# Attention: row sums and reciprocals carried by small transfers instead of TensorE, and every output projection in the next batch

## The chip, the cores and the metric

One core of one Trainium2 chip. The metric is the device time of one execution in microseconds (us); a verdict compares medians of several executions of both kernels on the same chip.

## The reference

A language-model tower of depth one over 8 batches of 1024 tokens, width 192. Only the first of its three parts matters here:

```python
h = take(table, x)                                   # (8, 1024, 192)
h = h + attention(layernorm(h), Wq, Wk, Wv, Wo)      # causal, 12 heads of 16
h = h + ffn(layernorm(h), ...)                       # channel attention, two of 8 experts
```

```python
scores = einsum('bhid,bhjd->bhij', q, k) * rsqrt(16)
scores = where(causal, scores, -inf)
attn = softmax(scores, axis=-1)
out = einsum('bhij,bhjd->bhid', attn, v)             # rows divided by their softmax sum
return einsum('bsd,od->bso', out, Wo)                # the output projection
```

## The kernel before

The first part runs from about 33 to 1118 us of the span; the channel attention and the experts follow, and the change doesn't touch them.

**Units.** The attention goes batch by batch, and in a batch by groups of GROUP = 4 heads, so there are 8 x 3 = 24 *units*. A unit has two *halves*: half 0 covers the queries 0 to 511 with 4 key tiles of 128, half 1 the queries 512 to 1023 with 8 key tiles. For each key tile and head there is one SCORE job: a matmul (L764) of 128 keys by up to 512 queries into one of two PSUM banks, and an Exp of ScalarE (L599) from there into `prob`. A SCORE job is one *slot*; half 0 has slots 0 to 15, half 1 slots 0 to 31. After the four slots of a key tile comes a VALUE job for the key tile before (L782): the product with `v`, whose 17th column is one, so that row 32h+16 of `o_ps` collects the softmax sum of head h. ScalarE copies `o_ps` to `on` (EVAC, L607) after the last VALUE of a half, which lies some slots into the next half.

**Jobs beside the slots.** Between the SCORE jobs of unit g other jobs are placed:

- MAX: for the *next* unit's queries, a bank of maxima. TensorE computes the scores again (L742, L747 for the mask), VectorE reduces them (L668). There are 11 in half 0 and 27 in half 1, and three PSUM banks (MAX_BANKS) between TensorE and VectorE. NEGATE and SHIFT turn the maxima into two more rows of `qs`, with a transpose, a copy of ScalarE (L592) and two small transfers issued by SyncE (L478).
- QK, PART and STACK: for the unit after the next. The projected queries and keys are split into bf16 parts (ScalarE, VectorE, GpSimd L538), and SyncE copies the parts into `qs` and `ks` with 12 transfers of 128 KB (L472), each to 16 partitions, in six pairs. All transfers of the attention, the gathering of tokens apart, go through SyncE's one queue, in the order of the job list.
- SUMS, SPREAD and NORM: for the half before. SUMS picks the four sum rows out of `on` and turns them by eight TensorE instructions (L790) into `side_ps`, VectorE takes the reciprocal (L684), SPREAD (ScalarE, L586) widens it to 128 columns, NORM turns it back by four transposes (L705) and VectorE multiplies `on` by it (L687). All stand in the job list at slots 6, 9 and 12 of both halves.
- OUT: the output projection of two tiles of 128 tokens, twelve TensorE instructions (L804) and an addition to `hid` by VectorE (L692). The pairs 0 and 1 stand in half 1 of the third unit of their batch at slots 17 and 23, the pairs 2 and 3 in half 1 of the first unit of the next batch.
- V, XT, STAT, LN: layer norm, transposes and values of the next batch (LN and XT in half 1 of the first unit, V in half 1 of the second).

**What sets the order.** `step` (L113) writes the list of a unit by hand: a job has a slot number and is put behind the SCORE and the MAX of that slot. Each engine walks through the same list and runs what belongs to it; semaphores with counts taken from the list connect them. `late` (L189) lets some jobs of ScalarE and VectorE run one or two SCORE jobs later. `tail_order` (L178) closes the attention after the last batch. The one PSUM bank `side_ps` serves SHIFT, SUMS, NORM and OUT in turn.

Of the kernel before, what the change touches and what calls it, by code (L numbers as in the profile page):

```python
# [6 lines left out]
HEADS, DH = 12, 16  # L7
P = 128
# [79 lines left out]
class Order:  # L88


    BANKED = {"QK": "prep", "V": "prep", "XT": "prep", "SHIFT": "side", "SUMS": "side", "NORM": "side", "OUT": "side"}
# [21 lines left out]
def step(o, g, maxi, prep, next_ln, outs):  # L113


    for half in range(NH):

        side = []
        if half == 0:
            if prep is not None:  # L120
                side += [(1, "QK", dict(g=prep, half=0)), (5, "PART", dict(g=prep, half=0)),
                         (5, "QK", dict(g=prep, half=1)), (9, "PART", dict(g=prep, half=1)),
                         (9, "STACK", dict(g=prep))]
            if g > 0 or outs:
                side += [(6, "SUMS", dict(g=(g - 1) % G, half=1)), (9, "SPREAD", {}), (12, "NORM", dict(g=(g - 1) % G, half=1))]
            side.append((3, "SHIFT", dict(g=g, half=1)))
            if next_ln:
                side += [(1 + 2 * i, "STAT", dict(i=i)) for i in range(TT)]
        else:
            side += [(6, "SUMS", dict(g=g, half=0)), (9, "SPREAD", {})]  # L130
            if maxi is not None:
                side.append((2, "SHIFT", dict(g=maxi, half=0)))
            side.append((12, "NORM", dict(g=g, half=0)))
            if prep is not None:
                side.append((28 if g == 1 else 4, "VALUES", dict(g=prep)))
            if next_ln:
# [7 lines left out]
            if g == G - 1:  # L144
                side += [(17 + 6 * i, "OUT", dict(pair=i, late=False)) for i in range(2)]
# [32 lines left out]
def tail_order():  # L178

    o = Order()  # L180
    o.add("SUMS", g=G - 1, half=1)
    o.add("SPREAD")
    o.add("NORM", g=G - 1, half=1)
# [24 lines left out]
def head_order():  # L208
# [9 lines left out]
    for g in range(2):  # L218
# [3 lines left out]
        o.add("STACK", g=g)  # L222
# [100 lines left out]
def build(nc, tok, table, wqk, wv, wo, wk2, wq2, wvT2, w2, r_w, r_b, fc_w, fc_b, pj_w, pj_b, ln, ln_cols, out):  # L323
# [10 lines left out]
    with whole:  # L334
# [27 lines left out]
        with attn:  # L362
# [29 lines left out]
            pick = sb("pick", [P, GROUP], f32)  # L392
            rsum = sb("rsum", [P, 4 * GROUP], f32)
            rsum_b = sb("rsum_b", [P, 4, GROUP, 32], f32)
# [28 lines left out]
            side_drained = sem("side_drained")  # L423
            sums_spread = sem("sums_spread")
            shifted = sem("shifted")
# [31 lines left out]
            def _(sp):  # L457
# [5 lines left out]
                def work(order, before, b):  # L463
                    for kind, w in order.jobs:
                        if kind == "STACK":

                            wait(sp, stacked, before("STACK", w, STACK_DMAS))

                            sp.wait_ge(part3_done, before("QK", w))
                            for s in range(SLOTS):  # L470
                                for dst, which, row in ((qs, Q_PARTS[s], 0), (ks, K_PARTS[s], P // 2)):
                                    sp.dma_start(dst[DH * s:DH * (s + 1), w["g"], :, :],  # L472
                                                 part[which][row:row + P // 2, w["g"] % 2, :]).then_inc(stacked, 16)
                        if kind == "SHIFT":

                            sp.wait_ge(side_drained, before("side", w, 1, 2))
                            for r in range(SHIFT):
                                sp.dma_start(qs[STACK + r:STACK + r + 1, w["g"], :, half_of(w)],  # L478
                                             shift_row[GROUP * r:GROUP * (r + 1), :]).then_inc(shifted, 16)

# [3 lines left out]
            def _(pool):  # L484
# [18 lines left out]
                pool.memset(pick[:, :], 0.0).then_inc(const_pool, 1)  # L503
# [7 lines left out]
                pool.affine_select(out=pick[:, :], in_=pick[:, :], compare_op=ALU.not_equal, fill=1.0, base=-DH,  # L511
                                   pattern=[[-32, GROUP]], channel_multiplier=1).then_inc(const_pool, 1)
# [50 lines left out]
            def _(act):  # L563
# [5 lines left out]
                def work(order, before, b):  # L569
                    for kind, w in late(order.jobs, {"XT": 1, "QK": 1, "SHIFT": 1, "EVAC": 1}):  # L570
# [3 lines left out]
                        if kind == "QK":  # L574

                            wait(act, stacked, before("STACK", w, STACK_DMAS, -STACK_DMAS * (w["g"] % 2)))
# [1115 lines left out]
```

## Time and profile before

| | us |
|---|---|
| median of 3 runs (lowest, highest) | 1911.95 (1907.33, 1918.75) |
| the profiled execution, its own time | 1918.06 |
| its span, first to last instruction | 1916.3 |
| TensorE matmul busy | 1729.3 (90%) |
| VectorE busy | 1068.4 (56%) |
| ScalarE busy | 897.5 (47%) |
| GpSimd busy | 447.1 (23%) |
| mean granted TensorE clock | 0.944 of full |

In the rows below PE is TensorE's matmuls, PEld its weight loads, DVE VectorE, ACT ScalarE, POOL GpSimd, and SPq SyncE's queue, with the time that issuing a transfer took. TensorE's matmuls are pipelined: each record has a tail that overlaps the next one, so the distance between starts says more than the duration. L12 is line 12 of the kernel before.

### The profile page before, as it was taken

The page shows a single profiled execution, that of the slowest core. Times are in us where ns is not written, and L with a number is a line of the kernel's source. Part 1 is how long each engine was busy: PE and PEld are TensorE (multiplying, and loading weights), DVE is VectorE, ACT ScalarE, POOL GpSimd, SP SyncE. Part 2 cuts the span into 40 slices and gives each one's busy share as a digit, 9 for nine tenths or more (in the row PEclk, how much of TensorE's full clock was granted, in tenths as well). Part 3 has the DMA queues.
Part 4 walks back from the last instruction along what each step waited for, and adds up shares of the span by engine and source line. Part 5 has one row for each costly group of instructions (what it writes and reads, how often), then busy time and mean ns, then how long its engine had stood idle before and what let it go on. Part 6 is the DMA issues. An engine that isn't in the chain of part 4 may idle for free. (4 is left out here: it accounts for less than half of the span.)

```text
span 1916.3 us, 29668 instructions
## 1 busy us (share of the span) xinstructions
PE 1729.3 (90%) x10878; PEld 1134.7 (59%) x10878; DVE 1068.4 (56%) x2263; ACT 897.5 (47%) x1921; POOL 447.1 (23%) x443
## 2 busy tenths in 40 slices
PE   4799999999999999999999859888599999999990
PEld 2344454444444544444444358888499999999990
DVE  4667766766777667767766246675522332323207
ACT  1166666666666665666666503332233434333320
POOL 3255311212212112122111132221112220222205
PEclk9689999999999999999999779897699999999995
DMA  3445432222234322222340000000222210222004
GB/s 59 65 71 80 70 40 35 34 34 35 34 48 47 40 34 35 34 35 35 48 48 7 1 14 1 1 1 1 71 62 63 62 50 12 62 62 62 1 1 131
DMA packets 59249, 77.87 MB, mean 41 GB/s; under 512 B 10386, under 2 KB 35348, under 8 KB 59124
## 3 DMA queue, kind: packets, MB, share of 16 engines
q1 hardware_dynamic: 56052, 69.92, 22.1%
q0 software_dynamic: 3072, 6.30, 1.6%
q8 instruction: 77, 1.26, 0.3%
q14 instruction: 48, 0.39, 0.1%
HBM read 31.75 MB, written 6.29 MB: 20 GB/s over the span
## 5 line engine op out<-in xcount | busy, mean ns | idle before, releaser
L599 ACT ACTIVATE prob<-score_ps 128x512 f32<-128x512 f32 (+3 forms) x1152 | 531.6, 490 | 371.7 <-PE score_ps L764 363.4
L668 DVE TENSOR_REDUCE maxima<-max_ps 128x1 f32<-128x512 f32 (+3 forms) x912 | 566.7, 654 | 212.5 <-PE max_ps L747 151.9
L764 PE MATMUL score_ps<-qs,ks 98*128 98x512 bf16 (+3 forms) x1152 | 364.4, 337 | 32.2 <-ACT prob L599 26.9
L742 PE MATMUL max_ps<-ks,qs 96*128 96x512 bf16 (+3 forms) x1152 | 356.9, 336 | 11.9 <-DMA ks<-part 10.4
L764 PEld LDWEIGHTS score_ps<-qs,ks 98*128 98x128 bf16 x1152 | 105.5, 101 | 341.0 <-ACT prob L599 247.3
L546 POOL TENSOR_SCALAR_AFFINE_SELECT prob<-prob 128x512 f32<-128x512 f32 x192 | 122.0, 635 | 720.5 <-ACT prob L599 720.4
L1602 PE MATMUL z_ps<-pj,act_h 128*128 128x192 f32 x1536 | 278.3, 326 | 0.0
L1391 ACT ACTIVATE act_h<-fc_ps,fcb 128x512 f32<-128x512 f32 x192 | 131.9, 687 | 312.3 <-PE fc_ps L1589 312.3
L1602 PEld LDWEIGHTS z_ps<-pj,act_h 128*128 128x128 f32 x1536 | 256.3, 189 | 13.0 <-issue 0.2
L782 PE MATMUL o_ps<-prob,v 128*17 128x512 f32 (+3 forms) x2304 | 247.9, 500 | 9.0 <-POOL prob L546 9.0
L1589 PE MATMUL fc_ps<-x1T,fc_high 128*128 128x512 f32 x576 | 223.0, 441 | 4.7 <-DVE fc_low L1465 4.7
L747 PE MATMUL max_ps<-mask,identb 128*128 128x128 bf16 x768 | 153.1, 224 | 0.0
L742 PEld LDWEIGHTS max_ps<-ks,qs 96*128 96x128 bf16 x1152 | 114.8, 100 | 63.8 <-issue 15.6
L1589 PE MATMUL fc_ps<-x1T,fc_low 128*128 128x512 f32 x384 | 152.1, 396 | 0.0
L1484 DVE TENSOR_TENSOR nrm<-z_ps,nrm 128x384 f32 (+1 forms) x32 | 17.8, 555 | 214.4 <-PE z_ps L1602 214.3
L1356 POOL TENSOR_TENSOR nrm<-nrm,ln_b 128x1536 f32 (+1 forms) x8 | 37.1, 4636 | 394.5 <-DVE row_stats L1489 394.5
L1589 PEld LDWEIGHTS fc_ps<-x1T,fc_high 128*128 128x128 f32 x576 | 105.3, 191 | 16.0 <-issue 5.2
L747 PEld LDWEIGHTS max_ps<-mask,identb 128*128 128x128 bf16 x768 | 77.2, 101 | 31.5 <-issue 1.3
L723 PE MATMUL prep_ps<-xT,wqk_sb 96*128 96x512 f32 x184 | 92.5, 627 | 0.0
L782 PEld LDWEIGHTS o_ps<-prob,v 128*17 128x17 f32 x2304 | 39.9, 95 | 81.7 <-ACT prob L599 39.3
L1460 DVE TENSOR_TENSOR x1T<-xt_ps,x1T 128x512 fp32r<-128x512 f32 (+1 forms) x32 | 21.9, 684 | 113.7 <-ACT x1T L1380 113.7
L1589 PEld LDWEIGHTS fc_ps<-x1T,fc_low 128*128 128x128 f32 x384 | 72.7, 189 | 18.2
(167 smaller groups left out, 1996.9 us busy)
## 6 DMA issues: line engine op xcount, KB each, us to landing
qs<-part SPq DMA_DIRECT2D x144, 128.0 KB
ks<-part SPq DMA_DIRECT2D x144, 128.0 KB
pj<-in_pj_w SPq DMA_DIRECT2D x16, 576.0 KB, 5.6
fc_raw<-in_fc_w SPq DMA_DIRECT2D x16, 384.0 KB, 3.4
fc_raw<-in_fc_w SPq DMA_DIRECT2D x32, 192.0 KB, 3.8
out_rows<-nrm SPq DMA_DIRECT2D x8, 768.0 KB, 3.9
qs<-shift_row SPq DMA_DIRECT2D x96, 4.0 KB
pjb<-in_pj_b SPq DMA_DIRECT2D x16, 96.0 KB, 5.9
```

Of the source, the lines that this page charges most:

```text
L546: pool.affine_select(out=tile, in_=tile, compare_op=ALU.is_ge, fill=0.0, base=0, pattern=[[0, GROUP], [1, P]], channel_multiplier=-1).then ...
L599: act.activation(prob[:, w["before"].get("BLOCK", 0) % PROBS, w["h"], c:HALF], score_ps[:, w["before"].get("SCORE", 0) % 2, c:HALF], ACT.E ...
L668: dve.tensor_reduce(maxima[:, w["t"], w["h"]:w["h"] + heads, w["c"]:w["c"] + 1].rearrange("p h c -> p (h c)"), max_ps[:, n % MAX_BANKS, 0: ...
L723: ins = pe.matmul(prep_bank(order, w), wqk_sb[:, w["g"], k, :], xT[:, k, half_of(w)], start=k == 0, stop=k == KT - 1)
L742: ins = pe.matmul(max_ps[:, n % MAX_BANKS, keys * i:keys * (i + 1)], qs[0:STACK, w["g"], w["h"] + i, P * w["t"]:P * (w["t"] + 1)], ks[0:ST ...
L747: ins = pe.matmul(max_ps[:, n % MAX_BANKS, keys * (i + 1) - P:keys * (i + 1)], identb[:, :], mask[:, :], start=False, stop=True)
L764: pe.matmul(score_ps[:, w["before"].get("SCORE", 0) % 2, c:HALF], ks[:, w["g"], w["h"], P * w["kt"]:P * (w["kt"] + 1)], qs[:, w["g"], w["h ...
L782: ins = pe.matmul(o_ps[32 * h:32 * h + VW, c:HALF], v[:, w["g"], w["kt"], h, :], prob[:, w["before"].get("VALUE", 0) % PROBS, h, c:HALF], ...
L1356: pool.tensor_tensor(rows, rows, ln_b[:, 2, :].unsqueeze(1).to_broadcast([P, TT, D]), ALU.mult).then_inc(finished, 1)
L1391: act.activation(act_h[:, i, :], fc_ps[:, n % FC_BANKS, :], ACT.Gelu_apprx_tanh, bias=fcb[:, batch.odd, i // FT, i % FT:i % FT + 1]).then_ ...
L1589: ins = pe.matmul(fc_ps[:, n % FC_BANKS, :], w[:, i // FT, k, columns], x1T[:, x, HALF * half:HALF * (half + 1)], start=step == 0, stop=st ...
L1602: ins = pe.matmul(z_ps[:, 2 * half + c // 2, D * (c % 2):D * (c % 2 + 1)], act_h[:, i, P * c:P * (c + 1)], pj[:, batch.odd, i // FT, i % F ...
```

## The change

- SUMS is now one transfer: the four sum rows of a half of `on` (4 x 512 numbers) go to `sums`, 128 partitions of 16 numbers. RECIP is VectorE's reciprocal of that, BACK one transfer that brings the result to four rows (`rsum_row`), and SPREAD four transfers that copy each row to 16 partitions of `rsum_b` (32 KB each). NORM is VectorE's product of `on` and `rsum_b`, both in SBUF. TensorE and ScalarE no longer take part, and SUMS and NORM no longer use `side_ps`.
- The slots: in half 0 SUMS 6, RECIP and BACK 10, SPREAD 14; in half 1 SUMS 6, RECIP and BACK 12, SPREAD 17. NORM comes in the next half or unit: of the unit before, half 0 at slot 4 of half 0, half 1 at slot 9 of half 1.
- STACK is divided into its six pairs of transfers: 0 to 2 at slots 11, 13 and 15 of half 0, 3 to 5 at slots 1, 5 and 9 of half 1. Only pair 0 waits on a semaphore.
- OUT of pairs 0 and 1 moves from half 1 of the third unit (slots 17 and 23) to half 0 of the first unit of the next batch (slots 8 and 12); for the last batch it goes to the tail. OUT waits for `normed`.

```diff
         if half == 0:
             if prep is not None:
                 side += [(1, "QK", dict(g=prep, half=0)), (5, "PART", dict(g=prep, half=0)),
                          (5, "QK", dict(g=prep, half=1)), (9, "PART", dict(g=prep, half=1)),
-                         (9, "STACK", dict(g=prep))]
+                         *((11 + 2 * s, "STACK", dict(g=prep, s=s)) for s in range(3))]
             if g > 0 or outs:
-                side += [(6, "SUMS", dict(g=(g - 1) % G, half=1)), (9, "SPREAD", {}), (12, "NORM", dict(g=(g - 1) % G, half=1))]
+                side += [(6, "SUMS", dict(g=(g - 1) % G, half=1)), (10, "RECIP", {}), (10, "BACK", {}), (14, "SPREAD", {}),
+                         (4, "NORM", dict(g=(g - 1) % G, half=0))]
             side.append((3, "SHIFT", dict(g=g, half=1)))
+            if g == 0 and outs:
+                side += [(8 + 4 * i, "OUT", dict(pair=i, late=True)) for i in range(2)]
...
         else:
-            side += [(6, "SUMS", dict(g=g, half=0)), (9, "SPREAD", {})]
+            side += [(6, "SUMS", dict(g=g, half=0)), (12, "RECIP", {}), (12, "BACK", {}), (17, "SPREAD", {})]
+            if g > 0 or outs:
+                side.append((9, "NORM", dict(g=(g - 1) % G, half=1)))
             if maxi is not None:
                 side.append((2, "SHIFT", dict(g=maxi, half=0)))
-            side.append((12, "NORM", dict(g=g, half=0)))
             if prep is not None:
                 side.append((28 if g == 1 else 4, "VALUES", dict(g=prep)))
+                side += [(1 + 4 * (s - 3), "STACK", dict(g=prep, s=s)) for s in range(3, SLOTS)]
...
-            if g == G - 1:
-                side += [(17 + 6 * i, "OUT", dict(pair=i, late=False)) for i in range(2)]
...
 def tail_order():
     o = Order()
+    o.add("NORM", g=G - 1, half=0)
     o.add("SUMS", g=G - 1, half=1)
+    o.add("RECIP")
+    o.add("BACK")
     o.add("SPREAD")
+    for i in range(2):
+        o.add("OUT", pair=i, late=True)
     o.add("NORM", g=G - 1, half=1)
...
             @block.sync
+                        if kind == "SUMS":
+                            sp.wait_ge(o_evacuated, before("EVAC", w, 1, 1))
+                            wait(sp, rsum_done, before("RECIP", w))
+                            sp.dma_start(sums[:, :], on[DH:P:32, w["g"], half_of(w)].rearrange("p (j e) -> p j e", j=32)).then_inc(sums_in, 16)
+                        if kind == "BACK":
+                            sp.wait_ge(rsum_done, before("RECIP", w))
+                            wait(sp, sums_spread, before("SPREAD", w, 16 * GROUP))
+                            sp.dma_start(rsum_row[:, :].rearrange("p (j e) -> p j e", j=32), rsum[:, :]).then_inc(rsum_back, 16)
+                        if kind == "SPREAD":
+                            sp.wait_ge(rsum_back, before("BACK", w, 16))
+                            wait(sp, normed, before("NORM", w))
+                            for h in range(GROUP):
+                                sp.dma_start(rsum_b[32 * h:32 * h + DH, :],
+                                             rsum_row[h:h + 1, :].unsqueeze(1).to_broadcast([1, DH, HALF])).then_inc(sums_spread, 16)
...
             @block.scalar
-                        if kind == "SPREAD":
-                            act.wait_ge(side_drained, before("side", w, 1, 1))
-                            act.activation(rsum_b[:, :, :, :], rsum[:, :].rearrange("p (t h) -> p t h", h=GROUP)
-                                           .unsqueeze(3).to_broadcast([P, 4, GROUP, 32]), ACT.Copy).then_inc(sums_spread, 1)
...
             @block.vector
-                        if kind == "SUMS":
-                            dve.wait_ge(side_filled, before("side", w, 1, 1))
-                            dve.reciprocal(rsum[:, :], side_ps[:, 0:4 * GROUP]).then_inc(side_drained, 1)
+                        if kind == "RECIP":
+                            dve.wait_ge(sums_in, before("SUMS", w, 16))
+                            wait(dve, rsum_back, before("BACK", w, 16))
+                            apart(dve)
+                            dve.reciprocal(rsum[:, :], sums[:, :]).then_inc(rsum_done, 1)
                         if kind == "NORM":
-                            dve.wait_ge(side_filled, before("side", w, 1, 1))
-                            dve.tensor_tensor(on[:, w["g"], half_of(w)], on[:, w["g"], half_of(w)], side_ps[:, :],
-                                              ALU.mult).then_inc(side_drained, 1)
+                            dve.wait_ge(sums_spread, before("SPREAD", w, 16 * GROUP))
+                            dve.tensor_tensor(on[:, w["g"], half_of(w)], on[:, w["g"], half_of(w)], rsum_b[:, :],
+                                              ALU.mult).then_inc(normed, 1)
...
             @block.tensor
-                        if kind == "SUMS":
-                            pe.wait_ge(o_evacuated, before("EVAC", w, 1, 1))
-                            for t in range(4):
-                                ins = pe.matmul(side_ps[:, GROUP * t:GROUP * (t + 1)], on[:, w["g"], HALF * w["half"] + P * t:HALF * w["half"] + P * (t + 1)],
-                                                pick[:, :], start=True, stop=True)
-                            ins.then_inc(side_filled, 1)
-                        if kind == "NORM":
-                            pe.wait_ge(sums_spread, before("NORM", w, 1, 1))
-                            for t in range(4):
-                                ins = transpose(side_ps[:, P * t:P * (t + 1)],
-                                                rsum_b[:, t, :, :].rearrange("p h c -> p (h c)"), ident[:, :])
-                            ins.then_inc(side_filled, 1)
                         if kind == "OUT":
+                            pe.wait_ge(normed, before("NORM", w))
```

## Rows read from the trace of the kernel before

**Rows 1.** Time windows, one unit: busy per engine, PEclk, DMA share, GB/s
```profile
568.90:611.30 42.40, 40.41 (x290) 19.28 (x289) 30.20 (x62) 26.26 (x59) 7.90 (x12) 1.00 0.33 38
```

**Rows 2.** Groups by line, then waits, both in 272 to 951 us
```profile
L599 ACT ACTIVATE prob<-score_ps 128x512 f32<-128x512 f32 (+2 forms) x762 | 353.6, 491 | 240.5 <-PE score_ps L764 235.0 <-issue 0.3
PEld max_ps L742 <- DVE maxima L668: 0.6, 4, 0.2
```

**Rows 3.** Timeline of TensorE in one unit: start, us, what
```profile
563.70 1.00 PE L790 MATMUL side_ps<-pick,on 128*128 128x4 f32 x8
564.57 0.32 PE L764 MATMUL score_ps<-qs,ks 98*128 98x384 bf16 x1
...
570.38 0.60 PE L764 MATMUL score_ps<-qs,ks 98*128 98x512 bf16 x2
...
574.40 0.39 PE L764 MATMUL score_ps<-qs,ks 98*128 98x512 bf16 x1
...
575.86 0.38 PE L764 MATMUL score_ps<-qs,ks 98*128 98x512 bf16 x1
...
577.38 0.60 PE L764 MATMUL score_ps<-qs,ks 98*128 98x512 bf16 x2
...
578.51 0.39 PE L764 MATMUL score_ps<-qs,ks 98*128 98x512 bf16 x1 [0.32 <-ACT prob L599]
...
580.65 0.39 PE L764 MATMUL score_ps<-qs,ks 98*128 98x512 bf16 x1
...
582.09 0.38 PE L764 MATMUL score_ps<-qs,ks 98*128 98x512 bf16 x1
```

**Rows 4.** Timeline of VectorE in half 1 of that unit
```profile
576.04 0.26 DVE L684 RECIPROCAL rsum<-side_ps 128x16 f32<-128x16 f32 x1 [0.16 <-PE side_ps L790]
...
582.02 0.68 DVE L687 TENSOR_TENSOR on<-on,side_ps 128x512 f32<-128x512 f32 x1
```

**Rows 5.** Timeline of SyncE's queue, the same unit
```profile
562.26 1.19 SPq L478 DMA_DIRECT2D qs<-shift_row  x2
568.90 0.62 SPq L472 DMA_DIRECT2D qs<-part  x1
```

**Rows 6.** Time windows around the transfers; DMA share and GB/s stand last
```profile
563.47:563.63 0.16, 0.16 (x3) 0.10 (x1) 0.00 (x0) 0.16 (x1) 0.00 (x0) 1.00 0.08 26
570.10:570.60 0.50, 0.50 (x9) 0.11 (x2) 0.50 (x2) 0.11 (x1) 0.23 (x1) 1.00 0.61 197
570.60:583.40 12.80, 12.13 (x87) 4.90 (x89) 9.89 (x19) 9.78 (x19) 0.97 (x2) 1.00 1.04 116
```

**Rows 7.** Time windows for the clock, and one wait of TensorE
```profile
112.00:1029.00 917.00, 886.24 (x6358) 435.66 (x6356) 648.18 (x1279) 582.18 (x1276) 219.77 (x288) 1.00 0.33 42
1025.20:1028.60 3.40, 2.52 (x27) 1.28 (x25) 2.55 (x5) 2.76 (x6) 0.63 (x1) 1.00 0.01 2
1028.60:1032.00 3.40, 3.40 (x20) 1.24 (x21) 0.82 (x2) 1.01 (x3) 0.63 (x1) 0.64 0.03 7
1070.00:1075.00 5.00, 4.42 (x24) 1.63 (x20) 0.69 (x1) 2.11 (x7) 0.84 (x2) 0.50 0.01 3
215.03 0.41 PE L782 MATMUL o_ps<-prob,v 128*17 128x128 f32 x8 [1.60 <-POOL prob L546]
```

**Rows 8.** Timeline of the tail of the attention
```profile
1103.53 0.60 ACT L607 ACTIVATE on<-o_ps 128x512 f32<-128x512 f32 x1 [1.75 <-PE o_ps L782]
...
1108.74 4.21 PE L804 MATMUL side_ps<-wo_sb,on 128*128 128x192 f32 x12 [0.78 <-DVE on L687]
...
1117.85 0.56 DVE L692 TENSOR_TENSOR hid<-side_ps,hid 128x384 f32<-128x384 f32 x1 [4.30 <-PE side_ps L804]
```

**Rows 9.** Timeline of TensorE at a projection
```profile
584.91 2.11 PE L804 MATMUL side_ps<-wo_sb,on 128*128 128x192 f32 x12
586.86 0.38 PE L764 MATMUL score_ps<-qs,ks 98*128 98x512 bf16 x1
```

**Rows 10.** DMA issues by line: KB each, median us to landing
```profile
ids<-in_tok SPq DMA_DIRECT2D x1, 32.0 KB, 1.8
```

More of the change, by code:

```diff
@@ L88 @@
 class Order:
-    BANKED = {"QK": "prep", "V": "prep", "XT": "prep", "SHIFT": "side", "SUMS": "side", "NORM": "side", "OUT": "side"}
+    BANKED = {"QK": "prep", "V": "prep", "XT": "prep", "SHIFT": "side", "OUT": "side"}
     def __init__(self):
@@ L221, in head_order @@
             o.add("PART", g=g, half=i)
-        o.add("STACK", g=g)
+        for s in range(SLOTS):
+            o.add("STACK", g=g, s=s)
         if g == 0:
@@ L391, in build @@
             identb = sb("identb", [P, P], bf16)
-            pick = sb("pick", [P, GROUP], f32)
-            rsum = sb("rsum", [P, 4 * GROUP], f32)
-            rsum_b = sb("rsum_b", [P, 4, GROUP, 32], f32)
+            sums = sb("sums", [P, HALF // 32], f32)
+            rsum = sb("rsum", [P, HALF // 32], f32)
+            rsum_row = sb("rsum_row", [GROUP, HALF], f32)
+            rsum_b = sb("rsum_b", [P, HALF], f32)
             on = sb("on", [P, G, N], f32)
@@ L423, in build @@
             side_drained = sem("side_drained")
+            sums_in = sem("sums_in")
+            rsum_done = sem("rsum_done")
+            rsum_back = sem("rsum_back")
             sums_spread = sem("sums_spread")
+            normed = sem("normed")
             shifted = sem("shifted")
@@ L465, in work @@
                         if kind == "STACK":
[L467 to L473, printed above, removed]
+                            s = w["s"]
+                            if s == 0:
+                                wait(sp, stacked, before("STACK", w, STACK_DMAS // SLOTS))
+                                sp.wait_ge(part3_done, before("QK", w))
+                            for dst, which, row in ((qs, Q_PARTS[s], 0), (ks, K_PARTS[s], P // 2)):
+                                sp.dma_start(dst[DH * s:DH * (s + 1), w["g"], :, :],
+                                             part[which][row:row + P // 2, w["g"] % 2, :]).then_inc(stacked, 16)
                         if kind == "SHIFT":
@@ L502, in _ @@
                 pool.memset(identb[:, :], 0.0).then_inc(const_pool, 1)
-                pool.memset(pick[:, :], 0.0).then_inc(const_pool, 1)
+                pool.memset(rsum_b[:, :], 0.0).then_inc(const_pool, 1)
                 pool.memset(mask[:, :], 0.0).then_inc(const_pool, 1)
@@ L509, in _ @@
                                        pattern=[[-1, P]], channel_multiplier=1).then_inc(const_pool, 1)
-                pool.affine_select(out=pick[:, :], in_=pick[:, :], compare_op=ALU.not_equal, fill=1.0, base=-DH,
-                                   pattern=[[-32, GROUP]], channel_multiplier=1).then_inc(const_pool, 1)
                 pool.affine_select(out=mask[:, :], in_=mask[:, :], compare_op=ALU.is_ge,
@@ L574, in work @@
                         if kind == "QK":
-                            wait(act, stacked, before("STACK", w, STACK_DMAS, -STACK_DMAS * (w["g"] % 2)))
+                            wait(act, stacked, before("STACK", w, STACK_DMAS // SLOTS, -STACK_DMAS * (w["g"] % 2)))
                             act.wait_ge(prep_filled, before("prep", w, 1, 1))
@@ L620, in _ @@
                 dve.wait_ge(const_dve, 4)
-                dve.wait_ge(const_pool, 9)
+                dve.wait_ge(const_pool, 8)
                 dve.wait_ge(weights_in, 16 * 3)
@@ L627, in work @@
                 def work(order, before, b):
-                    for kind, w in late(order.jobs, {"QK": 2, "V": 1, "SUMS": 1, "NORM": 1, "OUT": 1}):
+                    for kind, w in late(order.jobs, {"QK": 2, "V": 1, "OUT": 1}):
                         nb = 0 if order is HEAD else b + 1
@@ L699, in _ @@
                 pe.sem_inc(value_done, PROBS)
-                pe.wait_ge(const_pool, 9)
+                pe.wait_ge(const_pool, 8)
                 pe.wait_ge(const_dve, 4)
@@ L713, in work @@
                             wait(pe, prep_drained, before("prep", w, 1, 0 if order is HEAD else 1))
-                        if kind in ("SHIFT", "SUMS", "NORM", "OUT"):
+                        if kind in ("SHIFT", "OUT"):
                             pe.wait_ge(side_drained, before("side", w, 1, 1))
```

## The prediction

> **What bounds the kernel now.** I read the page's busy shares first, then the time windows of single units, then TensorE's timeline inside one unit, then SyncE's issues and the DMA rate beside them. One unit (a group of four heads of one batch; 24 in all) takes 42.4 us, and TensorE's records fill 40.4 us of it [rows 1]. That is not a solid bound, since records overlap. The timeline shows where TensorE really waits: a score matmul may start only when the Exp two scores back is done. In a run of plain slots two scores go out together and the third comes 1.13 us after the first (577.38 to 578.51, idle "<-ACT prob") [rows 3]. So each slot is set either by TensorE's work or by the pace of Exp, 0.49 us on average of all widths [rows 2] and about 0.54 us for 512 columns (just under half of those 1.13 us). VectorE is 71% busy [rows 1], and TensorE's loads for the maxima wait for it 0.6 us in 679 us [rows 2]. It must not stop for long, though: the maxima have three PSUM banks, so TensorE runs at most three MAX jobs ahead of it.
>
> **Work removed.** In half 1 of a unit the SUMS matmuls push the next score from about 0.54 us (Exp's pace) to 1.46 us (574.40 to 575.86): 0.92 us go. The four NORM transposes stand in 580.65 to 582.09, 1.44 us for two slots, which becomes the 1.13 us of the plain pattern: 0.31 us go [rows 3]. Half 0 has the same two jobs among narrower scores: SUMS holds 563.70 to 564.57, 0.87 us, nearly all of it TensorE's own work; of NORM I count 0.25 us, a little less than in half 1, since it saves the same transposes. The sum is 2.35 us per unit, times 24 units 56 us. ScalarE's SPREAD copy (0.63 us in 48 places) goes too; it lay beside VALUE matmuls, so I cost it at nothing, at most 0.3 us in a few units. VectorE's NORM reads SBUF instead of PSUM and stays near 0.69 us [rows 4]; the reciprocal stays at 0.25 us.
>
> **What SyncE's queue now carries.** Everything depends on this. STACK issues 12 transfers of 128 KB, 0.6 us each, from 568.90, 1.5 us before half 1 (which starts at 570.38) [rows 3, 5]. They are served more slowly than issued: the DMA engines are full from 570.6 to 583.4 at 116 GB/s [rows 6], 1.1 us per transfer. New transfers stand in the same queue, in list order: BACK, STACK 0 and 1, SPREAD (4 transfers of 32 KB), STACK 2 and 3, SHIFT, STACK 4, SUMS, STACK 5, BACK, SPREAD. VectorE waits for two of these landings: NORM at slot 9 of half 1 (for the SPREAD of half 0), and RECIP at slot 12 of half 1 (for SUMS). Behind a waiting VectorE stand the maxima, the V copies, and through the three banks TensorE.
>
> The price of SPREAD is the unknown. Its four transfers read one partition each and write 16. Lower bound: the stack transfers, which also write 16 partitions, run at 116 GB/s, giving 1.1 us for 128 KB. Upper bound: the shift-row transfer, whose source is 4 neighbouring partitions, shows 26 GB/s while nothing else moves [rows 6], giving 5.0 us. I take 5.0 us, because 16 engines reading one partition are nearer to the shift row than to the stack's 64 source partitions. If four source partitions were served side by side there, one partition could be no faster than that.
>
> The Trainium skill, page "SBUF — State Buffer", section "Door 1: The DMA port swizzle", says that bandwidth follows the number of ports that the partitions reach, with partitions 0 to 3 on one port (27.6 GB/s measured there) and 0 to 15 on four (104 GB/s). This trace agrees with both levels, 26 and 116 GB/s [rows 6]. By the rule an estimate for SPREAD is 4.8 us; if only the destination counted it would be 1.1 us.
>
> **The waits in half 1**, in us after its start, for a unit g=2 (no V, no LN). STACK now starts at -1.2, since the removed transposes shorten what is left of half 0 behind it. The first data move 1.2 to 1.3 us after an issue (562.26 in rows 5 against 563.47 in rows 6). STACK 0 and 1 are through at 4.4, SPREAD at 9.4. NORM would be reached at 7.6 (slot 9 starts at 7.2 in the trace, less SUMS' 0.92, plus the MAX of that slot and its reduce); it ends at 10.2 and holds TensorE 0.8 us at the fourth MAX behind it. STACK 2 to 4 then take 6.6 us to 16.0 and SUMS lands at 16.4. VectorE reaches RECIP at 12.1 (in the trace the NORM of that slot starts at 11.6 [rows 4]). TensorE fills three banks (slots 13 to 15), comes to the MAX of slot 17 at 14.0 and can go on only after landing, reciprocal and one 0.69 us reduce, at 17.3: 3.2 us. Together 4.0 us. A unit g=1 has V in half 1 (1.3 us more TensorE work ahead of RECIP), but V's next matmul needs a copy that VectorE has behind RECIP: 15.1 to 17.3, 2.2 us. In g=0, half 0 has the moved projections and half 1 has LN, so STACK starts 1.8 us earlier relative to half 1 and VectorE comes later: 1.5 us. STACK runs in 8, 7 and 7 such units: 12 + 15 + 28 = 55 us. In half 0 the sums are issued on an empty queue and need about 1.8 us, as the ids transfer did [rows 10], before a RECIP four slots later; no wait.
>
> **The clock.** From 112 to 1029 us the granted clock is full [rows 7]. It fell after TensorE's records thinned to 2.52 of 3.40 us (1025.2 to 1028.6): the next window shows 0.64 [rows 7]. TensorE standing still for 1.5 to 3.2 us leaves as little or less. A mean of 0.64 over 3.4 us is 2.4 us at half speed, and some of it lies behind the window: I take 3.4 us per fall, half of it lost where TensorE sets the pace, say 1.5 us. I count 16 falls in 22 units, 24 us. Lower bound: nothing, since TensorE idled 1.60 us before 215.03 and the clock held [rows 7]; upper bound in the rivals.
>
> **Projections.** An OUT holds TensorE 1.95 us (584.91 to 586.86) [rows 9], in unit g=2 half 1 before, in g=0 half 0 after; both places are full of TensorE work. Removing two saves 3.4 us in each of 8 units, adding two costs 3.5 us in 7: 27 less 24.5. In the tail the old chain from ScalarE's last copy to the last add is 1103.53 to 1118.41. New: two OUTs at half clock, 4.2 us each, start at once, and beside them run SUMS 2.1, RECIP 0.3, BACK 2.1, four SPREAD issues and their landing 4 us, NORM 0.7; then OUT 2 and 3 at 4.9 each: it ends near 1123, 4.5 us later [rows 8]. Net +2, or nothing against the extra saving in the last, slow-clock unit. I count 0.
>
> **Sum.** -56 + 55 + 24 + 0 = +23 us on the execution's own 1918.06 us (span 1916.3). The three timed runs have a median of 1911.95, 0.3% below the profiled execution, so the forecast is 1935 us.
>
> **Rivals.**
> *A, SPREAD is hidden (faster).* Place: the same four transfers. If they are served at 116 GB/s, 1.1 us, NORM never waits and SUMS lands at 13.0; only g=2 still holds TensorE, 1.4 us in 7 units (10 us), with some 4 falls of the clock (6 us). -56 + 16 = -40: 1872 us. For it: the burst at 570.1 reaches 197 GB/s, so writes can be buffered. Against: 26 GB/s on the shift row [rows 6]. It decides below about 3.6 us for the four: waits and falls grow from 16 to 79 us between 1.1 and 5.0 us, and 56 is met there. Chance 0.20.
> *B, the waits come but the clock holds.* -56 + 55: 1911 us, no change. For it: the clock ignored the wait before 215.03; the maxima catch up after a wait. Against: rows 7. Chance 0.18.
> *C, the falls last longer.* In the last unit the clock stays at 0.50 through 1070 to 1075 [rows 7]; if each of the 16 falls lasts 6.8 instead of 3.4 us, another 24 us: 1959 us and up. Chance 0.12.
> *Forecast*, 1920 to 1950: chance 0.50.
>
> Within 0.5% is what a measurement of this kernel can't tell from no change (1902 to 1922). Faster: A and a third of B, 0.26. Same: the rest of B and a little of the forecast, 0.17. Slower: 0.57. The forecast's own range is 1915 to 1958; the full range, down into A and up over most of C, is 1876 to 1966.
>
> **What the new profile would show.** Right: VectorE's RECIP and NORM idle before them "<-DMA sums" and "<-DMA rsum_b", 3 to 4 us long in half 1 of g=2 and nearly nothing in half 0; TensorE's MAX waiting "<-DVE maxima" (0.6 us in the interior now) for 50 us in sum; the DMA rate dipping to some 27 GB/s for 5 us inside each stack; half-clock slices in the interior; SUMS and NORM gone from TensorE and half 0 about 1.1 us shorter. Wrong: SPREAD's packets passing in about 1 us; RECIP not waiting; interior clock 1.00 throughout; or a unit that loses more than 2.6 us, which would mean that ScalarE's copy or the side bank had been the limit.

## The result: 1932.19 us, 1.1% slower

The changed kernel takes 1932.19 us (median of 5 runs, 1930.35 to 1939.17) against 1911.95 us (1907.33 to 1919.13) for five runs of the kernel before on the same chip: a ratio of 1.0107, 95% interval 1.0078 to 1.0137. Its profiled execution took 1930.35 us with a span of 1928.6 us. The forecast was 1935 us. The total is close, but three of its four terms are not the ones that were measured. That they nearly cancel is luck, and which did what could be told only from the runs below.

In the changed kernel L789 is the score matmul, L767 and L772 the maxima, L691 their reduction, L709 RECIP, L712 NORM, L816 OUT, L498 SUMS, L503 BACK, L509 SPREAD. The first view is the page:

```profile
PE 1680.0 (87%) x10302; PEld 1057.3 (55%) x10302; DVE 1067.8 (55%) x2263; ACT 872.7 (45%) x1873; POOL 447.3 (23%) x442
...
rsum_b<-rsum_row SPq DMA_DIRECT2D x192, 32.0 KB, 4.2
```

The second is the waits of all engines in 212 to 1020 us (in total us, times, longest us):

```profile
DVE rsum L709 <- DMA sums<-on: 73.9, 18, 5.8
PEld max_ps L767 <- DVE maxima L691: 46.0, 39, 5.0
PE max_ps L767 <- DVE maxima L691: 30.3, 12, 4.5
DVE on L712 <- DMA rsum_b<-rsum_row: 2.8, 6, 0.8
```

TensorE has 49 us less to do than before (1680.0 against 1729.3 busy), and the kernel is longer. The new wait is RECIP's, for the sums: 73.9 us in 18 places, of up to 5.8 us. NORM's wait, the other one, is next to nothing. Behind VectorE stands TensorE with its loads for the maxima, 46.0 us in these 808 us where it was 0.6 in 679 [rows 2] (the lines PEld and PE overlap and don't add).

One batch in the windows of its six halves (us, busy per engine with counts, granted clock, DMA share, GB/s), in the order g=0, g=1, g=2, and after them the interior, the first window of [rows 7]:

```profile
474.20:490.50 16.30, 16.12 (x113) 9.48 (x110) 11.12 (x30) 9.28 (x22) 4.19 (x6) 1.00 0.07 19
490.50:519.60 29.10, 26.84 (x192) 12.79 (x188) 21.54 (x47) 17.97 (x38) 5.01 (x7) 1.00 0.62 57
519.60:532.50 12.90, 12.60 (x96) 5.70 (x92) 9.61 (x20) 9.12 (x22) 4.82 (x6) 1.00 0.02 3
532.50:561.80 29.30, 27.01 (x185) 12.28 (x182) 19.59 (x36) 16.44 (x34) 3.13 (x6) 1.00 0.66 65
561.80:574.70 12.90, 12.60 (x96) 5.67 (x92) 9.62 (x20) 9.12 (x22) 4.78 (x7) 1.00 0.01 2
574.70:604.40 29.70, 24.28 (x161) 7.43 (x158) 19.11 (x35) 16.23 (x34) 3.73 (x6) 0.89 0.65 64
...
112.00:1029.00 917.00, 836.92 (x5679) 370.84 (x5679) 630.92 (x1248) 546.78 (x1203) 216.51 (x283) 0.97 0.45 49
```

Half 0 of g=1 and g=2 takes 12.9 us; before, the same slots took 14.0. Half 1 of g=2 has lost two projections and still takes 29.7 us, with TensorE busy for 24.28 of them and a mean clock of 0.89; of that half the timelines of SyncE, ScalarE, VectorE and TensorE:

```profile
576.13 2.45 SPq L509 DMA_DIRECT2D rsum_b<-rsum_row  x4
...
584.25 0.61 SPq L486 DMA_DIRECT2D qs<-part  x1
584.90 0.62 SPq L486 DMA_DIRECT2D ks<-part  x1
585.62 0.60 SPq L498 DMA_DIRECT2D sums<-on  x1
586.27 0.56 SPq L486 DMA_DIRECT2D qs<-part  x1
586.87 0.59 SPq L486 DMA_DIRECT2D ks<-part  x1
...
578.58 0.58 ACT L630 ACTIVATE on<-o_ps 128x512 f32<-128x512 f32 x1
...
583.17 0.69 DVE L712 TENSOR_TENSOR on<-on,rsum_b 128x512 f32<-128x512 f32 x1 [0.40 <-DMA rsum_b<-rsum_row]
...
590.92 0.25 DVE L709 RECIPROCAL rsum<-sums 128x16 f32<-128x16 f32 x1 [4.96 <-DMA sums<-on]
...
591.77 0.61 PE L767 MATMUL max_ps<-ks,qs 96*128 96x512 bf16 x1 [3.51 <-DVE maxima L691]
```

ScalarE has `on` ready at 579.16. SyncE, which issues one transfer after another from 573.52 on, comes to the sums 6.5 us later, at 585.62, and VectorE sees them at 590.92, after another 5.3 us; TensorE, three banks ahead, stands still for 3.51 us, and its clock is half from 590.1 to 596.9 us. The matmul of 512 columns then takes 0.61 us instead of 0.38.

### The profile page after: what moved, and what is told of

Its sections match the earlier page's. It is cut to its first block and busy times, and to the rows that moved or that the text cites. A ratio compares the mean times of both kernels' runs of the same rounds, so it can differ in the third digit from the quotient of the medians.

```text
span 1928.6 us, 28879 instructions
## 1 busy us (share of the span) xinstructions
PE 1680.0 (87%) x10302; PEld 1057.3 (55%) x10302; DVE 1067.8 (55%) x2263; ACT 872.7 (45%) x1873; POOL 447.3 (23%) x442
## 5 line engine op out<-in xcount | busy, mean ns | idle before, releaser
L691 DVE TENSOR_REDUCE maxima<-max_ps 128x1 f32<-128x512 f32 (+3 forms) x912 | 568.2, 655 | 171.5 <-PE max_ps L772 124.0
L789 PE MATMUL score_ps<-qs,ks 98*128 98x512 bf16 (+3 forms) x1152 | 371.9, 345 | 41.7 <-ACT prob L622 35.8
L767 PE MATMUL max_ps<-ks,qs 96*128 96x512 bf16 (+3 forms) x1152 | 364.6, 342 | 46.9 <-DVE maxima L691 36.4
L789 PEld LDWEIGHTS score_ps<-qs,ks 98*128 98x128 bf16 x1152 | 101.5, 98 | 379.9 <-ACT prob L622 278.7
L807 PE MATMUL o_ps<-prob,v 128*17 128x512 f32 (+3 forms) x2304 | 255.0, 514 | 12.3 <-POOL prob L574 12.3
L767 PEld LDWEIGHTS max_ps<-ks,qs 96*128 96x128 bf16 x1152 | 115.9, 101 | 107.0 <-DVE maxima L691 67.5
L772 PE MATMUL max_ps<-mask,identb 128*128 128x128 bf16 x768 | 155.0, 227 | 0.0
L772 PEld LDWEIGHTS max_ps<-mask,identb 128*128 128x128 bf16 x768 | 78.3, 102 | 32.9 <-issue 4.5
L1472 DVE TENSOR_TENSOR x1T<-xt_ps,x1T 128x512 fp32r<-128x512 f32 (+1 forms) x32 | 21.9, 684 | 114.3 <-ACT x1T L1392 114.3
```

Of the source, the lines that this page charges most:

```text
L691: dve.tensor_reduce(maxima[:, w["t"], w["h"]:w["h"] + heads, w["c"]:w["c"] + 1].rearrange("p h c -> p (h c)"), max_ps[:, n % MAX_BANKS, 0: ...
L767: ins = pe.matmul(max_ps[:, n % MAX_BANKS, keys * i:keys * (i + 1)], qs[0:STACK, w["g"], w["h"] + i, P * w["t"]:P * (w["t"] + 1)], ks[0:ST ...
L772: ins = pe.matmul(max_ps[:, n % MAX_BANKS, keys * (i + 1) - P:keys * (i + 1)], identb[:, :], mask[:, :], start=False, stop=True)
L789: pe.matmul(score_ps[:, w["before"].get("SCORE", 0) % 2, c:HALF], ks[:, w["g"], w["h"], P * w["kt"]:P * (w["kt"] + 1)], qs[:, w["g"], w["h ...
L807: ins = pe.matmul(o_ps[32 * h:32 * h + VW, c:HALF], v[:, w["g"], w["kt"], h, :], prob[:, w["before"].get("VALUE", 0) % PROBS, h, c:HALF], ...
```

## The experiments

All times are medians; a ratio is to runs of the kernel before on the same chip in the same series (medians 1908.08 for numbers 1, 3, 6 and 7, 1911.83 for 2, 4, 8 and 9, 1911.88 for 5; differences across series are uncertain by these 4 us). "Tail" is from the last score to the last add: 17.2 us in the kernel before, 21.9 in the changed one.

**1. All landings out of the stack's way.** The changed kernel with this edit:

```diff
-            side += [..., (12, "RECIP", {}), (12, "BACK", {}), (17, "SPREAD", {})]
+            side += [..., (22, "RECIP", {}), (22, "BACK", {}), (26, "SPREAD", {})]
-                side.append((9, "NORM", dict(g=(g - 1) % G, half=1)))
+                side.append((14, "NORM", dict(g=(g - 1) % G, half=1)))
```

> Only slots are moved: in half 1 RECIP and BACK go from slot 12 to 22, SPREAD from 17 to 26, NORM from 9 to 14. Transfers and their order are the same. Theory (VectorE's waits for the two landings, and through the three PSUM banks TensorE's, ate the gain): both waits vanish, 56 us less than before, 1850 to 1872 us, clock full in the interior. Rival (the work taken from TensorE was not worth 56 us, because Exp sets the pace anyway): no better than 1895 us although VectorE no longer waits.

Measured 1878.39 us, ratio 0.9851 (0.9818 to 0.9884). The waits and what hangs on them are worth 54 us, and the kernel is faster than the one before; it is 6 us above the top of the expected window, since the removed work brings less than counted (below).

**2. RECIP alone.** Only the first of these two edits; NORM stays at slot 9.

> Only RECIP, BACK and SPREAD of half 1 are moved (12, 12, 17 to 22, 22, 26); NORM stays at slot 9, where it can wait for the SPREAD of half 0. Theory of the prediction (NORM's wait holds TensorE 0.8 us in g=2 only): 0 to 8 us above the kernel with NORM at 14, which took 1878; 1878 to 1886 us. Rival (the landing of SPREAD is as late as that of the sums, so NORM's wait matters as much as RECIP's): 1895 us or more.

Measured 1874.88 us (1874.04 to 1878.31), ratio 0.9817 (0.9786 to 0.9848). NORM's wait costs nothing: by the ratios the two kernels are equal, and the time is 3 us below the expected window. This is the fastest kernel of the study, 1.8% below the one before. Its interior has no wait for the sums at all, and from 215 us, where a fall that began at 208 ends, to 1020 us the clock is full; its halves, in the same order as above:

```profile
333.90:350.20 16.30, 16.12 (x113) 9.47 (x110) 11.13 (x29) 9.27 (x22) 4.22 (x6) 1.00 0.18 20
350.20:377.90 27.70, 26.70 (x193) 12.85 (x190) 21.56 (x48) 17.97 (x38) 5.02 (x8) 1.00 0.63 59
...
390.80:418.50 27.70, 26.71 (x185) 12.29 (x182) 19.65 (x37) 16.42 (x34) 3.13 (x6) 1.00 0.60 65
418.50:431.40 12.90, 12.60 (x97) 5.67 (x93) 9.62 (x20) 9.11 (x22) 4.78 (x7) 1.00 0.20 9
431.40:455.60 24.20, 21.94 (x161) 6.91 (x158) 19.12 (x35) 16.00 (x34) 3.71 (x6) 1.00 0.72 76
...
212.00:1020.00 808.00, 772.47 (x5398) 347.83 (x5396) 597.73 (x1190) 514.52 (x1137) 166.29 (x228) 1.00 0.46 46
```

Its only line of waits between the maxima and TensorE's loads in that stretch:

```profile
PEld max_ps L767 <- DVE maxima L691: 6.3, 19, 0.3
```

Half by half against the changed kernel this gives the price of the waits with their falls of the clock: 29.1 less 27.7 is 1.4 us in g=0, 29.3 less 27.7 is 1.6 us in g=1, 29.7 less 24.2 is 5.5 us in g=2.

**3. An eighth of SPREAD's bytes.** The changed kernel with SPREAD cut to 64 of 512 columns (the quotients of the other columns are left out):

```diff
-                sp.dma_start(rsum_b[32 * h:32 * h + DH, :],
-                             rsum_row[h:h + 1, :].unsqueeze(1).to_broadcast([1, DH, HALF])).then_inc(sums_spread, 16)
+                sp.dma_start(rsum_b[32 * h:32 * h + DH, 0:64],
+                             rsum_row[h:h + 1, 0:64].unsqueeze(1).to_broadcast([1, DH, 64])).then_inc(sums_spread, 16)
```

> SPREAD copies only the first 64 of the 512 columns (the products of the other columns are wrong); the number, order and places of the transfers are the same. Theory (the bytes read from one partition are the price, 5 us for the four transfers): the sums land some 4 us earlier, NORM never waits, RECIP waits under 3 us and in g=2 alone for long; 1865 to 1885 us, what rival A of the prediction gives. Rival (the number of transfers and SyncE's issues delay the sums): within 8 us of the changed kernel's 1932.

Measured 1898.11 us (1889.67 to 1898.95), ratio 0.9934 (0.9912 to 0.9955): 34 of the 54 us go, more than the rival allows and fewer than the theory wanted. SPREAD's bytes are the larger part of the price, but RECIP is still late. First two windows of half 1 in a unit g=2 (its four SPREAD issues, and the stack behind them), then the timelines of SyncE and VectorE there:

```profile
563.00:567.00 4.00, 3.63 (x33) 1.25 (x31) 3.50 (x6) 3.60 (x7) 0.00 (x0) 1.00 0.21 47
567.00:573.00 6.00, 5.68 (x37) 1.71 (x37) 3.24 (x6) 4.16 (x8) 0.00 (x0) 1.00 0.89 127
```

```profile
563.62 2.45 SPq L509 DMA_DIRECT2D rsum_b<-rsum_row  x4
...
571.42 0.60 SPq L498 DMA_DIRECT2D sums<-on  x1
572.07 0.56 SPq L486 DMA_DIRECT2D qs<-part  x1
...
576.55 0.25 DVE L709 RECIPROCAL rsum<-sums 128x16 f32<-128x16 f32 x1 [4.58 <-DMA sums<-on]
```

The four issues alone take 2.45 us of SyncE, in which the DMA engines are little used (share 0.21) and the rest of the stack is put off. And the sums, issued at 571.42, are used at 576.55, 5.1 us later, where it was 5.3 with the full bytes ahead of them. What stands *behind* them in the queue is the sixth pair of the stack.

**4. The last pair behind.** The changed kernel with the sixth STACK pair at slot 14 instead of 9, so that it is issued after BACK:

```diff
-                side += [(1 + 4 * (s - 3), "STACK", dict(g=prep, s=s)) for s in range(3, SLOTS)]
+                side += [(1 + 4 * (s - 3) + 5 * (s == 5), "STACK", dict(g=prep, s=s)) for s in range(3, SLOTS)]
```

> The changed kernel with the sixth pair of the stack transfers issued at slot 14 instead of 9, behind BACK. In the trace the sums' packets are through at 588.3 us but VectorE gets its signal at 590.9, when the data of the sixth pair, issued behind them, are through too. Theory (the signal of the sums stands behind writes of transfers that were issued later): the sums land 1.5 to 2.5 us earlier, the wait of RECIP in g=2 falls from 5.0 to about 3 us, 15 to 30 us less than the changed kernel, 1900 to 1917 us. Rival (the signal waits only for what was issued before it): RECIP's wait stays at 5 us, 1928 to 1936 us.

Measured 1905.16 us (1902.22 to 1912.19), ratio 0.9970 (0.9953 to 0.9988), 27 us less than the changed kernel. The views are SyncE's and VectorE's timelines in a unit g=2, and the waits of 212 to 1020 us:

```profile
576.05 0.60 SPq L498 DMA_DIRECT2D sums<-on  x1
580.57 0.57 SPq L503 DMA_DIRECT2D rsum_row<-rsum  x1
581.19 0.58 SPq L486 DMA_DIRECT2D qs<-part  x1
...
580.29 0.25 DVE L709 RECIPROCAL rsum<-sums 128x16 f32<-128x16 f32 x1 [3.86 <-DMA sums<-on]
```

```profile
DVE rsum L709 <- DMA sums<-on: 56.7, 19, 4.3
```

RECIP waits 3.9 us, where the theory had about 3. From issue to RECIP it is now 4.2 us instead of 5.3. Nothing ahead of the sums was changed, and their issue lies 6.4 us behind the end of ScalarE's copy as before (6.5), so a transfer issued later did delay them. In the changed kernel the packets that carry the sums (64 bytes each) are through at about 588.4 us, 2.5 us before RECIP; here at 579.0, 1.3 us before it. The pair issued behind them in the changed kernel has packets running until 591.3, so RECIP, at 590.9, did not wait for all of that pair.

The Trainium skill, page "DMA: Bandwidth & Descriptors", section "Queues, rings and completion order", says that the semaphore's increment is a write that lands only after every *earlier* write of its DMA engine. That may be part of it, since the fifth pair was issued ahead of the sums; that 1.1 us also goes when only a *later* pair is taken away is what this run shows beside it. Whether that pair's writes get ahead of the increment, or only slow the fifth pair's, no run here tells.

**5. Both.** Edits 3 and 4 in one kernel.

> The changed kernel with both part measures at once: each SPREAD transfer carries 64 of its 512 columns (the other columns of rsum_b are not written, so the quotients are not formed), and the sixth STACK pair stands at slot 14 instead of 9. Alone the first took 34 us off the changed kernel and the second 27 us; moving RECIP, BACK and SPREAD out of the stack's way took 54 to 57. Theory (the wait of RECIP is made of two delays in a row, SPREAD's bytes ahead of the sums and one transfer behind them): together they leave RECIP a wait of under 2 us in g=2 and give 1874 to 1886 us, a ratio of 0.980 to 0.987 to the kernel before. Rival (what is late is the start of the sums' issue, since SyncE's queue runs in list order behind the 12 STACK issues at 1.1 us each): RECIP still waits 3 to 4 us in g=2, and the time stays at 1890 to 1900 us.

Measured 1879.98 us (1877.17 to 1884.29), ratio 0.9852 (0.9818 to 0.9887): 52 of the 54 to 57 us. The time is the theory's. The wait is in part the rival's: RECIP waits 3.5 and 3.3 us in two of the six units g=2 between 212 and 1020 us, 1.8 to 2.2 us in the other four. VectorE's timeline in one of each kind, with SyncE's issue of the second, then the waits and a window:

```profile
321.05 0.25 DVE L709 RECIPROCAL rsum<-sums 128x16 f32<-128x16 f32 x1 [3.49 <-DMA sums<-on]
...
439.22 0.58 SPq L498 DMA_DIRECT2D sums<-on  x1
443.08 0.25 DVE L709 RECIPROCAL rsum<-sums 128x16 f32<-128x16 f32 x1 [1.83 <-DMA sums<-on]
```

```profile
DVE rsum L709 <- DMA sums<-on: 24.4, 19, 3.5
PEld max_ps L767 <- DVE maxima L691: 19.1, 36, 2.5
```

```profile
212.00:1020.00 808.00, 768.79 (x5371) 345.62 (x5373) 594.92 (x1185) 514.25 (x1133) 166.19 (x227) 1.00 0.25 40
```

What parts the two kinds is when SyncE comes to the sums: 6.2 us after `on` is ready in the two with the long wait, 4.8 in the three with 1.8 or 1.9 us. So the late issue, the rival's cause, is there beside the theory's two. The three banks of maxima cover some 1.4 us of a wait (in the changed kernel RECIP waited 4.96 us and TensorE 3.51), and the clock doesn't fall in these units. What is over counts in full: half 1 takes 24.5 or 24.6 us where RECIP waits 1.8 or 1.9, and 26.0 or 26.2 where it waits 3.3 or 3.5, against 24.2 without a wait. In the changed kernel 5 us cost 5.5, with the clock.

**6. The clock by itself.** The changed kernel with twelve matmuls of 512 columns whose result nobody reads, for TensorE at slot 16 of half 1 in g=2, which reach it where it waits (their code is left out here):

```diff
+            if g == 2 and prep is not None:
+                side.append((16, "FILL", {}))
```

> The changed kernel with twelve extra matmuls of 512 columns (bf16, into the free side bank, result unused, 2.6 us) at slot 16 of half 1 in each unit g=2, where TensorE stands still for 3.4 us. Theory (the clock falls after that wait and a fall costs 1.5 us or more): the extra work is hidden by the wait, the falls in g=2 vanish, 8 to 20 us less than the changed kernel, 1912 to 1924 us. Rival B (the clock's falls cost nothing): 1930 to 1936 us. If the filler isn't hidden: up to 18 us more, 1950 us.

Measured 1927.62 us (1922.37 to 1928.45), ratio 1.0097 (1.0068 to 1.0127), above the window. In g=2 the experiment did what it should: no fall there, and half 1 takes 27.5 instead of 29.7 us although work was added. So this fall of 6.8 us costs some 2.2 us, and the wait alone 3.3 us of the 5.5; in the two units where the changed kernel's fall lasts 3.4 us the same difference is 1.7 and 1.3 us. The kernel has three falls of 3.4 us elsewhere instead (375.5, 935.3 and 1020.6 us), in units where the changed kernel has none. The attention ends 8.7 us earlier (1127.2 against 1135.9 us), but the part behind it, the same in both, takes 5.9 us longer. In the total it is inconclusive.

**7 and 8. The projections alone.** The kernel before with nothing but OUT moved, first at slots 8 and 12 of half 0, then at 8 and 14:

```diff
+            if g == 0 and outs:
+                side += [(8 + 4 * i, "OUT", dict(pair=i, late=True)) for i in range(2)]    # then 6 * i
...
-            if g == G - 1:
-                side += [(17 + 6 * i, "OUT", dict(pair=i, late=False)) for i in range(2)]
...
 def tail_order():
+    for i in range(2):
+        o.add("OUT", pair=i, late=True)
```

> The kernel before with the move of the projections alone (pairs 0 and 1 to slots 8 and 12 of half 0 of the next batch, the last ones in the tail). Theory: 3.4 us less in eight units, 3.5 us more in seven, the tail some 8 us longer at most: 1908 to 1918 us. Rival (half 0 is too full, the projections collide there with the side bank): over 1925 us.

> The kernel before with the moved projections at slots 8 and 14 instead of 8 and 12. With 12, slot 12 took 3.71 us, where NORM and the projection stand one behind the other and share the side bank. Theory (that collision, 1.2 us in each of seven units, is a thing of the old NORM, and beside it the move costs only the tail and the last batch, 6 to 8 us): ratio to before 1.003 to 1.007, 1914 to 1921 us. Rival (the move itself costs 20 us, in the changed kernel too): 1926 us or more.

Measured 1929.23 us, ratio 1.0111 (1.0073 to 1.0149), 11 us above the expected window and where the rival had it; and 1922.30 us (1920.19 to 1930.04), ratio 1.0068 (1.0034 to 1.0102), a time just past the window's end of 1921 and a ratio inside its own. TensorE in half 0 of g=0, with slots 8 and 12:

```profile
487.89 0.63 PE L707 MATMUL side_ps<-ident,rsum_b 128*128 128x128 f32 x4
...
489.45 2.22 PE L806 MATMUL side_ps<-wo_sb,on 128*128 128x192 f32 x12 [0.93 <-DVE on L689]
```

NORM and OUT share slot 12 and `side_ps`, and OUT waits 0.93 us for the bank. With 14 that goes (half 0 of 18.2 instead of 18.8 us), yet the move still costs about 10 us in the medians: g=0 takes 4.2 us more and g=2 3.4 less (half 1 of 25.1 instead of 28.5), together 0.8 more per batch, and the tail grows by 5.9. In the changed kernel NORM has left the bank, and g=0 takes only 3.4 us more there (16.3 against 12.9 in the halves without OUT).

**9. The last unit arranged for the tail.** Kernel 1 with the first two projections of the last batch back in its last unit (RECIP at 12, NORM of half 0 at 22, OUT at 23 and 27).

> The kernel with RECIP at 22 and NORM at 14, and in the last unit alone, which has no STACK and no MAX, RECIP and BACK at 12, SPREAD at 17, NORM of half 0 at 22 and the projections of pairs 0 and 1 at 23 and 27, so that the tail has only pairs 2 and 3. Theory (the tail grew by 4.7 us because two projections stand there at half clock, and the last unit has room for them): 3 to 8 us less than 1878, 1870 to 1875. Rival (the last unit is as full as the tail, or VectorE waits there for the spread rows): 1878 to 1884 us.

Measured 1879.77 us (1877.06 to 1882.26), ratio 0.9833 (0.9801 to 0.9864): the rival. The last unit takes 43.0 instead of 38.7 us, and the tail stays at 21.5 us, as it is set by another chain. The timelines of SyncE, VectorE and TensorE of the changed kernel show it:

```profile
1116.62 0.60 SPq L498 DMA_DIRECT2D sums<-on  x1
...
1118.66 0.25 DVE L709 RECIPROCAL rsum<-sums 128x16 f32<-128x16 f32 x1 [14.49 <-DMA sums<-on]
1127.42 0.69 DVE L712 TENSOR_TENSOR on<-on,rsum_b 128x512 f32<-128x512 f32 x1 [5.23 <-DMA rsum_b<-rsum_row]
1128.26 4.18 PE L816 MATMUL side_ps<-wo_sb,on 128*128 128x192 f32 x12 [6.66 <-DVE on L712]
...
1135.34 0.56 DVE L717 TENSOR_TENSOR hid<-side_ps,hid 128x384 f32<-128x384 f32 x1 [2.31 <-PE side_ps L816]
```

From RECIP to NORM it is 8.8 us by BACK and SPREAD; the kernel before had its reciprocal at 1105.82 and its product at 1108.00, 2.2 us. The moved projections (1115.8 and 1119.4) are long done by then, so moving them ahead changes nothing. With nothing else in the queue the sums need 2.0 us from issue to RECIP here, against 5.3 in the stack.

## Why the prediction came out as it did

In the two profiled executions the span grows by 12.3 us (the medians by 20.2; the profiled execution of before lay 6.1 us above its median, that of after 1.8 below). The attention's end moves by +17.5 us (1118.4 to 1135.9), and the untouched part behind it takes 5.2 us less; in the kernels here that part varies between 792.7 and 800.2 us. The clock falls at different places in it, but no run here shows that this is the reason. The prediction had +23 for the attention. Term by term:

| term | predicted | measured |
|---|---|---|
| work removed | -56 | -47, 24 units of 1.95 |
| waits | +55 | some +45, what the clock leaves of 59.5 |
| clock | +24 | some +14, 7 falls of 1.3 to 2.5 |
| projections and tail | 0 | +1: -3 in the interior, +5 in the tail |
| first batch and last unit, beyond these | none | +4, what is left over |
| the part behind | none | -5 |

**Work removed: mis-sized.** Half 0 loses 1.1 us as predicted (14.0 to 12.9). Half 1 loses 0.8 to 1.0 instead of 1.23, so a unit loses 1.95 us and 24 units 47. The step that failed is SUMS in half 1: I set the gap that would remain to 0.54 us, Exp's mean pace. The fastest kernel shows the same two slots:

```profile
435.41 0.39 PE L789 MATMUL score_ps<-qs,ks 98*128 98x512 bf16 x1
...
436.39 0.39 PE L789 MATMUL score_ps<-qs,ks 98*128 98x512 bf16 x1 [0.37 <-ACT prob L622]
```

The scores go in twos with a gap behind them, and this is the gap: 0.98 us, so 1.46 less 0.98 or 0.48 us was saved where 0.92 stood in the sum. NORM's 0.31 us came out at 0.35 to 0.43.

**What SyncE's queue carries: the size right, the ground for it weak.** Each of SPREAD's transfers takes 4.2 us in the median from issue to landing, and with nothing beside them the packets of the four pass in 4.8 us (594.38 to 599.21): the 5.0 us that I took, not the 1.1 of rival A. Experiment 3 shows that this decides most of the price. But the shift row's 26 GB/s [rows 6] did not show a limit of its source partitions: its four packets of 1 KB ran one behind the other, 45 ns each, with a DMA share of 0.08. SPREAD's 64 packets of 2 KB took 0.92 us each with a share of 0.77. That both come to 26 or 27 GB/s is not shown to have one cause, so the upper bound was right in part by luck.

**The waits: right in place, wrong in make-up.** RECIP in half 1 of g=2 was to be reached by the landing 16.4 us after the half's start; it came at 16.2 (590.92 less 574.7). But the sum had the sums land as soon as the queue came to them. In truth they were issued at 10.9, their packets were through at 13.7, sooner than I had counted, and 2.5 us went until VectorE could see it; in the tail, with an empty queue, it is 0.5 us (1118.19 to 1118.66). That delay was not in my working, and it is luck that it made up for the queue being faster. Nor was SyncE's own time: the sum had the DMA engines set the pace, but SyncE issued without a pause from 573.52 on (2.45 us for SPREAD, up to 1.66 for a stack transfer), and the sums stand behind the stack's fifth pair in its list: data that were ready at 4.5 left at 10.9. NORM was to wait 2.6 us and hold TensorE 0.8 in each g=2; it waits 0.40 us. Half 1 by half 1: g=0 costs 1.4 (predicted 1.5), g=1 1.6 (2.2), g=2 about 3.3 without the clock (4.0). With 8, 7 and 7 units that is 11 + 11 + 23 = 45, which with 14 for the falls makes the 59.5 us between the ends of attention of the changed kernel and kernel 1 (1135.9 and 1076.4 us).

**The clock: too many falls, each too cheap.** I counted 16 falls at 1.5 us. From 204 us to the last unit there are 7, one in g=2 of each batch from the second to the seventh and one in a g=0. Four of them last 6.8 us (as 590.1 to 596.9) and three 3.4 us; against experiment 6 the long ones cost 2.0 to 2.5 us, the two short ones in g=2 1.7 and 1.3, about 14 us in all. Three more lie in the first batch (136, 180 and 198 us), where the kernel before had none behind 111 us; experiment 2, without RECIP's waits, has three there too, so they are not the price of these waits. The falls follow TensorE's standing still for 3.4 to 4.5 us in g=2; after 1.0 to 1.7 us in g=0 and g=1 it did not fall but once, as it had not after the 1.60 us of [rows 7]. That row was in hand and was used for the lower bound alone: it should have taken g=0 and g=1 out of the count. Why the one unit g=0 fell, after 1.74 us, stays open: another, also after 1.74, did not.

**Projections: right within 2 us, the saving in the last unit not.** Half 0 of g=0 grew by 3.4 us where 3.5 was predicted, and g=2 fell by 3.4 where 3.4 was. From ScalarE's last copy to the last add it took 19.9 us instead of 14.9, where 4.5 more was predicted. The interior gives back 3.4 us, as two projections leave eight units and enter seven, and the net is +1 where I had +2. I set this +2 against an extra saving in the slow-clock last unit and wrote 0. That saving is not there: the last unit takes 37.9 us instead of 40.8, 2.9 less, where the removed work and two projections are worth 5.3 elsewhere. Its clock was half for 27.3 us (1081.6 to 1108.9), where the kernel before had 20.5 (1067.1 to 1087.6). This and the three falls in the first batch are in the +4 of the table; how it divides is not shown.

**The rivals.** A falls by SPREAD's own duration. B falls by the granted clock of 0.97 in the interior. C was half right: falls of 6.8 us do occur in the interior, but four of them and not 16. The forecast held by luck in its sizes: 9 us less saved, 1 us of projections and 4 us in the first batch and the last unit stood against 20 us less of waits and clock and 5 us in a part that the change doesn't touch. The mechanism, VectorE waiting for the sums in a loaded queue, TensorE behind it and the clock behind that, is the one predicted.

## What to carry to other kernels

A small transfer instead of work on TensorE is free only if the engine that waits for it is reached later than the landing *under the load of the queue it stands in*; count what is issued ahead of it and right behind it, and the issuing engine's own time for each. Here the same change gives +1.1% with the reciprocal at slot 12 and -1.8% with it at slot 22. A rotation of buffers (three banks of maxima) covers a wait up to a point (1.4 us here) and nothing beyond it, and where TensorE stood still for 3.4 to 4.5 us the clock fell too, so moving the consumer (54 us) was worth more than shortening the transfers ahead (34 us). And of a removed instruction count the gap that stays, from the same place in the pattern, not from a mean pace.

## What was not expected of the hardware

- A transfer of 8 KB whose packets had all passed was seen by its waiting engine only 2.5 us later, while 128 KB transfers ran beside it; with nothing issued behind it for some microseconds it came 1.1 us sooner (4.2 against 5.3 us after its issue). The same transfer in the tail, with an empty queue, took 2.0 us, 0.5 of them behind its last packet.
- Four transfers from one partition each to 16 partitions, 128 KB in all, took 4.8 us with nothing beside them, 27 GB/s, at a DMA share of 0.77; a packet of 2 KB took 0.92 us, where one of the stack's of the same size took 0.27 to 0.36 (589.5 to 591.3 us).
- Four issues in a row cost SyncE 2.45 us with 512 and with 64 columns each, and with 64 columns each the DMA engines' share in these 4 us was 0.21.
